# Three kinds of change to a graph kernel: read nodes ordered by level, ends fetched as one row of history, and the deepest rounds in TensorE

### What is the reference?

```python
def step(f, _):                                   # layer 0, ten times
    up = jnp.maximum(f[edge_dst] - f[edge_src], 0.0) * sqrt_w
    inf_norm = jax.ops.segment_max(up, edge_src, num_segments=n)
    inf_norm = jnp.maximum(inf_norm, 0.0)
    return (f + inf_norm, None)
out, _ = jax.lax.scan(step, signal, None, length=10)
...
x = _layernorm(x + out, axis=-1)
...
feat_src = feat * (out_deg ** (-0.5))[:, None]    # layer 1
msg = feat_src[src] + edgeFeat
agg = jax.ops.segment_sum(msg, dst, num_segments=N)
rst = (agg @ weight) * (in_deg ** (-0.5))[:, None] + bias
x = _layernorm(x + rst, axis=-1)
```

### What does the change do?

Three things change.

The nodes with active ends are no longer the classes AR1 and AR2 in the history. VectorE and TensorE find a level for each of them: a node of level 0 has only ends whose nine values are known once BR is done, a node of level 1 has ends in BR or level 0, and so on up to level 3; all deeper ones form a rest of 4 columns. To find the levels, GpSimd gathers the four last values of 71 columns of records (`tails`); TensorE, with one-hot tiles, looks up the flag of the node at each end, three times, and then its new place; 85 matmuls put the edge numbers and the history rows of the ends in level order. The records are then gathered in that order, in 100 columns instead of 88.

The rounds of a level need no exchange: each active end's row of nine values comes from `hist_d` in one gather, and the ten rounds of the level run in VectorE on end. The rest of 4 columns (11 columns of ends) fetches its ends outside the rest in the same way and takes the others in each of nine rounds from 11 matmuls. Only one store of the history is left for each block of a level; the tables `tab_d` are gone. For AU1 and AU2 the place in the history is looked up in TensorE too, in three passes over 108 columns.

The order of GpSimd's and VectorE's other work is laid around this: the x blocks and the records of BU, AU1 and AU2 stand between the levels. The path for inputs that do not fit the capacities stands later in the program; its condition now also holds when a level is too small.

The core of the diff:

```diff
+LEVELS = [[29, 8, 1], [16, 7, 2, 1, 1, 1, 1], [7, 3, 1, 1, 1], [4, 2, 1, 1, 1], [4, 2, 1, 1, 1, 1, 1]]
+REST = 4
+LEVEL_AT = [sum(lv[0] for lv in LEVELS[:g]) for g in range(len(LEVELS) + 1)]
+NA = LEVEL_AT[-1]
+OLD_NODES = CAPS[AR1][0] + CAPS[AR2][0]
+TAILS = CAPS[AR1][0] + COLS_OF[AR2]
...
+STEPS = [(0, 0, 10), (0, 10, 20), (0, 20, 29), (1, 0, 16), (2, 0, 7), (3, 0, 4)]
...
+            for it in range(HIST):
+                sp.wait_ge(s_ahead, it + 1)
+                sp.dma_start(hist_d.rearrange("(c p) f -> p c f", p=P)[:, 0:CAPS[BR][0], it * C:(it + 1) * C],
+                             f_read[:, NA:READ_COLS, :]).then_inc(s_hist, 16)
+            for b, (g, lo, hi) in enumerate(STEPS):
+                sp.wait_ge(s_cdone, b + 1)
+                at = CAPS[BR][0] + LEVEL_AT[g] + lo
+                sp.dma_start(hist_d.rearrange("(c p) f -> p c f", p=P)[:, at:at + hi - lo, :],
+                             own_b[b][:, :, 0:HW]).then_inc(s_cstored[b % 2], 16)
+            sp.wait_ge(s_cdone, len(STEPS) + 1)
+            sp.dma_start(hist_d.rearrange("(c p) f -> p c f", p=P)[:, CAPS[BR][0] + LEVEL_AT[REST]:READ_COLS, :],
+                         rest_out).then_inc(s_cstored[0], 16)
...
+            for c in range(TAILS):
+                nc.gpsimd.indirect_dma_start(
+                    tails[:, c, :], None, rec_d.rearrange("n (k f) -> (n k) f", f=4),
+                    bass.IndirectOffsetOnAxis(ap=e_tail[:, c:c + 1], axis=0),
+                    bounds_check=ROWS * (RW // 4) - 1, oob_is_err=False).then_inc(s_tails, 16)
...
+            def level_records(g):
+                for layer, n in enumerate(LEVELS[g]):
+                    for c in range(n):
+                        at = LEVEL_AT[g] + c
+                        nc.gpsimd.indirect_dma_start(
+                            rec[:, level_cols(g, layer) + c, :], None, rec_d,
+                            bass.IndirectOffsetOnAxis(ap=e_full[:, layer, at:at + 1], axis=0),
+                            bounds_check=ROWS - 1, oob_is_err=False).then_inc(s_level[g], 16)
+            def ends_from_history(target, index, landed, cols=READ_COLS):
+                nc.gpsimd.indirect_dma_start(target, None, hist_d[0:P * cols],
+                                             bass.IndirectOffsetOnAxis(ap=index, axis=0),
+                                             bounds_check=P * cols - 1, oob_is_err=False).then_inc(landed, 16)
+            def level_histories(b):
+                g, lo, hi = STEPS[b]
+                known = CAPS[BR][0] + LEVEL_AT[g]
+                pool.wait_ge(s_cfill, FILLED.index(b) + 1)
+                for c in range(hi - lo):
+                    at = LEVEL_AT[g] + lo + c
+                    ends_from_history(own_b[b][:, c, C:OWN], i_full[:, 0, at:at + 1], s_cgot[b % 3], known)
+                if more_b[b] is not None:
+                    m = 0
+                    for layer in range(1, len(LEVELS[g])):
+                        for c in range(LEVELS[g][layer]):
+                            at = LEVEL_AT[g] + c
+                            ends_from_history(more_b[b][:, m, :], i_full[:, layer, at:at + 1], s_cgot[b % 3], known)
+                            m += 1
+            def history(b):
+                h = b % 2
+                pool.wait_ge(s_fill, b + 1)
+                for col, n, at in gathered_layers(b):
+                    for c in range(n):
+                        ends_from_history(hist_b[h][:, at + c, :], unread_index(col + c), s_hgot[h])
...
+            records(BR, 0, COLS_OF[BR])
+            bu = [(BU, c) for c in range(COLS_OF[BU])]
+            fill_in(bu, 20)
+            pool.wait_ge(s_full, 1)
+            for g in range(len(LEVELS)):
+                level_records(g)
+            pool.wait_ge(s_hist, HIST * 16)
+            level_histories(0)
+            level_histories(1)
+            fill_in(bu, 14)
+            level_histories(2)
+            fill_in(bu, 12)
+            for b in range(3):
+                pool.wait_ge(*block_stored(b))
+            level_histories(3)
+            fill_in(early_au, 36)
+            pool.wait_ge(*block_stored(3))
+            level_histories(4)
+            fill_in(bu, 20)
+            pool.wait_ge(*block_stored(4))
+            level_histories(5)
+            fill_in(bu, 20)
+            pool.wait_ge(*block_stored(5))
+            pool.wait_ge(s_cfill, FILLED.index(6) + 1)
+            for c in range(NRE):
+                ends_from_history(rest_in[:, c, :], rest_at[:, c:c + 1], s_cgot[0],
+                                  CAPS[BR][0] + LEVEL_AT[REST])
+            fill_in(early_au, len(early_au))
+            fill_in(bu, len(bu))
+            pool.wait_ge(s_restd, 1)
+            fill_in(late_au, len(late_au))
+            for h in range(2):
+                pool.wait_ge(s_resd[h], 16 * (NB // 2 + (1 if h == 0 else 0)))
+            pool.wait_ge(s_made, 1)
+            new_rows(BR)
+            pool.wait_ge(s_made, 2)
+            for c in range(NA):
+                put_row(level_col_of(c))
+            pool.wait_ge(*block_stored(6))
+            pool.wait_ge(s_auidx, 1)
+            history(0)
+            history(1)
+            pool.wait_ge(s_made, 3)
+            new_rows(BU, 0, 50)
+            history(2)
+            new_rows(BU, 50)
+            for b in range(3, len(UN_BLOCKS)):
+                history(b)
+            for b, (k, lo, hi) in enumerate(UN_BLOCKS):
+                pool.wait_ge(s_made, 4 + b)
+                new_rows(k, lo, hi)
...
-            def round_of(it):
-                for k, n in ((AR2, COLS_OF[AR2]), (AR1, CAPS[AR1][0])):
-                    for c in range(COL0[k], COL0[k] + n):
-                        nc.gpsimd.indirect_dma_start(rec[:, c, 0:C], None, tab_d[it], read_index(c),
-                                                     bounds_check=P * HC - 1, oob_is_err=False).then_inc(s_round[k], 16)
...
-            for it in range(HIST):
-                if it == 0:
-                    for k in (AR1, AR2):
-                        pool.wait_ge(s_rec[k], COLS_OF[k] * 16)
-                for k in (AR1, BR):
-                    pool.wait_ge(s_tab[k], (1 + it) * 16)
-                round_of(it)
-                if it < HIST - 1:
-                    for k, c in fillers[len(fillers) * it // (HIST - 1):len(fillers) * (it + 1) // (HIST - 1)]:
-                        records(k, c, c + 1)
...
+            def turn_ends(t, n, parts):
+                for q, (c0, c1) in enumerate(quads(n)):
+                    if c0 in parts:
+                        hots.n += 1
+                        pe.wait_ge(s_hot, hots.n)
+                    if q >= 8:
+                        pe.wait_ge(s_hcopy, turned_ends.n - 7)
+                    for c in range(c0, c1):
+                        at = q % 8 * SIDE + (c - c0) * P
+                        mm = nc.tensor.matmul(ps_all[:, at:at + P], t["hot"][:, c, :], ident_h, start=True, stop=True)
+                    turned_ends.inc(mm)
...
+            def look_up(t, n, *tables):
+                wants.n += 1
+                pe.wait_ge(s_want, wants.n)
+                pe.wait_ge(s_hcopy, turned_ends.n)
+                for b, (c0, c1) in enumerate(batches(n)):
+                    if b >= 2:
+                        pe.wait_ge(s_used, looks.n - 1)
+                    for c in range(c0, c1):
+                        at = (b % 2 * 4 + (c - c0) // 8) * SIDE + (c - c0) % 8 * OLD_NODES
+                        for k, table in enumerate(tables):
+                            mm = nc.tensor.matmul(ps_all[:, at:at + OLD_NODES], t["turned"][:, c, :], table,
+                                                  start=k == 0, stop=k == len(tables) - 1)
+                    looks.inc(mm)
+            turn_ends(ar_t, TAILS, (0, 24, 48))
+            for k in range(3):
+                look_up(ar_t, TAILS, flag_h[k])
...
+            look_up(ar_t, TAILS, slot_hi, slot_lo)
+            pe.wait_ge(s_put, 1)
+            nc.tensor.matmul(ps_small[:, 128:132], ones2, faults2, start=True, stop=True)
+            for c in range(OLD_NODES):
+                nc.tensor.matmul(ps_put[:, 0:2 * NA], put_p[:, c, :], put_v0[:, c, :], start=c == 0, stop=c == OLD_NODES - 1)
+            for layer, (tile, nodes) in enumerate(((put_v1, PUT_NODES1), (put_v2, PUT_NODES2))):
+                for n, c in enumerate(nodes):
+                    nc.tensor.matmul(ps_put[:, (layer + 1) * 2 * NA:(layer + 2) * 2 * NA], put_p[:, c, :], tile[:, n, :],
+                                     start=n == 0, stop=n == len(nodes) - 1)
+            nc.tensor.matmul(ps_put_high, put_p[:, CAPS[AR1][0], :], put_v3.rearrange("p a b -> p (a b)"),
+                             start=True, stop=True).then_inc(s_putok, 1)
+            pe.wait_ge(s_rhot, 1)
+            for j in range(NRE):
+                t = nc.tensor.transpose(ps_rest[:, j * P:(j + 1) * P], rest_hot[:, j], ident[:])
+            t.then_inc(s_rturn, 1)
+            for it in range(1, ITERATIONS):
```

(210 more changed lines are left out.)

991 lines of the change are left out of this document (647 added, 344 removed).

### What did one profiled run look like?

One profiled execution on the slowest core, in us unless ns is written; L12 is line 12 of the kernel. 1 busy time (PEld: TensorE's weight loads), 2 busy tenths in 40 slices (PEclk: granted clock), 3 DMA queues, 4 the chain that ended last, 5 costly groups with the idle time before them and its releaser, 6 DMA issues.

```text
span 3768.2 us, 15748 instructions
## 1 busy us (share of the span) xinstructions
PE 357.0 (9%) x2106; PEld 321.1 (9%) x2106; DVE 2227.2 (59%) x4080; ACT 108.9 (3%) x209; POOL 2816.2 (75%) x2687
## 2 busy tenths in 40 slices
PE   1100000000100000000000000000000000355455
PEld 1000000000000000000000000000000000355444
DVE  9888888979711143366565984116630360477778
ACT  0000000000000000000000000010100000011111
POOL 7777777777767777777777877777777777777771
PEclk9999999999999999999999999999999999766677
DMA  2122212139222155333333111022011112455553
GB/s 40 22 33 33 32 23 28 22 57 29 23 33 47 26 128 122 54 114 113 107 103 97 32 33 34 11 34 68 24 49 44 38 30 56 107 132 149 130 140 100
DMA packets 446101, 235.02 MB, mean 62 GB/s; under 512 B 332104, under 2 KB 403967, under 8 KB 444840
## 3 DMA queue, kind: packets, MB, share of 16 engines
q1 hardware_dynamic: 268094, 95.48, 12.7%
q0 software_dynamic: 87328, 74.02, 11.5%
q10 hardware_dynamic: 90570, 64.49, 7.2%
HBM read 126.98 MB, written 110.93 MB: 63 GB/s over the span
## 4 chain that ended last, share of the span: by engine, by line
POOL 49%; issue 16%; DVE 3%; DMA 1%; POOLq 1%; PE 0%; SPq 0%; DVEq 0%
POOL arena L874 18%; POOL arena L864 10%; POOL arena L936 9%; POOL x_d L887 9%; POOL arena L882 3%; DVE arena L2042 1%; DVE arena L2038 1%; DMA tab_d<-arena 1%; POOLq L874 0%; PE ps_all L1139 0%; POOLq L864 0%; DMA arena<-tab_d,arena 0%; DMA rec_d<-arena 0%; POOLq L936 0%; DVE arena L1947 0%
## 5 line engine op out<-in xcount | busy, mean ns | idle before, releaser
L805 POOL DMA_INDIRECT arena<-in_x_dram,arena x784 | 800.3, 1021 | 261.9 <-issue 255.4
L874 POOL DMA_INDIRECT arena<-tab_d,arena x639 | 696.5, 1090 | 194.7 <-issue 194.7
L864 POOL DMA_INDIRECT arena<-rec_d,e_idx x429 | 460.4, 1073 | 152.1 <-issue 133.8
L936 POOL DMA_INDIRECT arena<-x_d,arena x392 | 410.0, 1046 | 128.5 <-issue 128.5
L887 POOL DMA_INDIRECT x_d<-arena x323 | 329.7, 1021 | 98.5 <-issue 98.5
L1769 DVE TENSOR_TENSOR ps_all<-arena 128x640 f32<-128x640 f32 (+6 forms) x101 | 108.9, 1079 | 436.6 <-DMA arena<-hist_d,arena 254.0
L1139 PE MATMUL ps_all<-arena 128*128 128x128 f32 x1176 | 233.4, 386 | 170.6 <-DVEq L2046 170.6
L1139 PEld LDWEIGHTS ps_all<-arena 128*128 128x128 f32 x1176 | 223.8, 296 | 181.6 <-issue 171.7
L1117 PE MATMUL ps_all<-ident,arena 128*128 128x128 f32 x98 | 23.2, 407 | 2259.6 <-DVEq L2009 2259.6
L1117 PEld LDWEIGHTS ps_all<-ident,arena 128*128 128x128 f32 x98 | 17.7, 211 | 2263.3 <-issue 2142.3
L1935 DVE TENSOR_TENSOR ps_all<-arena,ps_all 128x1664 f32<-128x1664 f32 x9 | 17.1, 1896 | 299.5 <-DMA arena<-tab_d,arena 299.5
(11 more groups left out here) (262 smaller groups left out, 1557.6 us busy)
## 6 DMA issues: line engine op xcount, KB each, us to landing
x_d<-arena ACTq DMA_DIRECT2D x48, 520.0 KB, 2.8
arena<-x_d SPq DMA_DIRECT2D x48, 520.0 KB, 4.0
arena<-in_x_dram,arena POOLq DMA_INDIRECT x784, 2.4
rec_d<-arena ACTq DMA_DIRECT2D x14, 896.0 KB, 10.3
arena<-in_x_dram ACTq DMA_DIRECT2D x48, 256.0 KB, 2.8
out_dram<-arena ACTq DMA_DIRECT2D x48, 256.0 KB, 2.6
arena<-tab_d,arena POOLq DMA_INDIRECT x639, 2.4
tab_d<-arena SPq DMA_DIRECT2D x9, 1120.0 KB, 4.7
```

What stands on the lines that cost most here:

```text
L805: nc.gpsimd.indirect_dma_start(hidden[h][:, c, a * C:(a + 1) * C], None, x, bass.IndirectOffsetOnAxis(ap=gx[:, a, g * GC + c:g * GC + c + ...
L864: nc.gpsimd.indirect_dma_start(rec[:, c, :], None, rec_d, bass.IndirectOffsetOnAxis(ap=e_idx[:, c:c + 1], axis=0), bounds_check=ROWS - 1, ...
L874: nc.gpsimd.indirect_dma_start(rec[:, c, 0:C], None, tab_d[it], read_index(c), bounds_check=P * HC - 1, oob_is_err=False).then_inc(s_round ...
L936: nc.gpsimd.indirect_dma_start(got[h][:, c, :], None, x1_d[0:N], bass.IndirectOffsetOnAxis(ap=src_g[:, at:at + 1], axis=0), bounds_check=N ...
```

### How long did it take before?

| | |
|---|---|
| time, median of 3 runs | 3759.59 us (3758.79 to 3763.58) |
| span of the profiled execution | 3768.2 us |
| GpSimd (POOL) busy | 2816.2 us, 75% of the span |
| VectorE (DVE) busy | 2227.2 us, 59% |
| TensorE (PE) busy | 357.0 us, 9% |
| ScalarE (ACT) busy | 108.9 us, 3% |
| indirect DMA instructions of GpSimd | 784 for edge ends, 429 for records, 639 in the rounds, 108 from the history, 323 scatters, 392 for layer 1 |

### What did the forecast say?

GpSimd's indirect DMA issues were taken to bound the kernel from the end of the sort to the last gather. 3760 - 644 (463 fewer issues) + 275 (new waits) = 3391 us; predicted 3390 us, between 3300 and 3490.

### Faster or slower?

Run time went down by 13.2%.

The changed kernel takes 3266.74 us (median of 4 runs, 3265.57 to 3269.14) against 3761.59 us before; the ratio is 0.8684, 95% interval 0.8672 to 0.8696. The forecast was 3390 us, 3300 to 3490.

The account below looks back on a forecast made before the run.

Parts of the forecast that it names:

- waits of GpSimd for VectorE and stores: From the sort to the last gather: GpSimd would newly wait for VectorE, now ahead of it no longer, 275 us in all.
- What bounds the kernel: From the end of the sort, about 1081 us, to the last gather: GpSimd's indirect DMA issues bound, and VectorE waits.
- The count: Indirect DMAs: 639 round gathers go; 71 tails, 12 record columns, 91 rows and 2 scatters come: 463 fewer, worth 644 us.
- The price of an issue: Each indirect DMA in the rounds costs busy time plus gap, (696.5 + 194.7)/639 = 1.39 us.
- Longer rows should cost no more to issue: Gathers of longer rows: issue cost stays, since the history's gathers cost 1.39 us already.
- for the level order, ahead of the gathers of records in that order: Lookups and placing end near 1395 us, GpSimd's tails and 103 records near 1325: 70 us of wait.
- for the end of BR's rounds: BR's rounds shrink from 22.7 us to about 16, leaving about 15 us of wait open.
- for the three blocks of level 0: At level 0, its three blocks leave GpSimd 60 us of new waits.
- for levels 1 to 3: At levels 1 to 3, GpSimd gets new waits of about 20 us each.
- for BU's rounds, ahead of its scatters: BU's ten rounds before its scatters leave GpSimd 50 us of new waits.
- for the last blocks: The last blocks add some 20 us of new waits.
- The way to a slower kernel: 24 x pairs stretch from 15.45 to over 31 us, queued with wider gathers: 380 us more, about 3775 us; slower, chance 0.03.

### Why was the prediction wrong in size and right in direction?

The forecast was 3391 us, 369 us less; measured were 3266.74 us, 495 us less. The main cause of the measured outcome is the number of GpSimd's indirect DMAs, 463 fewer at 1.30 us from start to start, in an order of work that no longer ties them to VectorE's rounds. That they are the bound is shown, for the stage of the scatters, by 325 scatters added to the kernel after, which cost 424 us, 1.31 us each. Ahead of that stage the trace shows it: between the sort and the last stage GpSimd waits 65 us in all, and the rest of its idle time is the 0.3 us in front of each issue. That the order belongs to it is shown by the kernel before with 459 of its round gathers left out: it gained only 320 us of 597, as GpSimd then waited 303.0 us for the table stored after each round. The table gives the account for the stretch between the sort and the last stage. Its measured side comes from the profiled executions before and after, whose spans differ by 504.5 us, where the median times differ by 494.9 us. "Disturbance" is the time that is left over when 1.30 us for each issue and the waits are taken off:

| | forecast | measured |
|---|---|---|
| 463 fewer issues | -644 us, at 1.39 us | -602 us, at 1.30 us |
| more disturbance of the issues that are left | 0 | +43 us (115 to 158 us) |
| waits of GpSimd for VectorE and stores | +275 us | +57 us (18 to 75 us) |
| sum | -369 us | -502 us |

**What bounds the kernel.** The step said that GpSimd's issues bound it from the end of the sort to the last gather. Right, before and after.

**The count.** 463 fewer issues were forecast, and the trace has 1036 instead of 1499.

**The price of an issue.** The step priced the removed ones at the mean of the old rounds, 1.39 us. That mean held 0.09 us of disturbance: the gathers' mean was 1090 ns where an undisturbed one takes 1.00 us. This part does not leave with the gather, as long as GpSimd issues on end: VectorE's work stays and holds up whichever issue comes next (158 us of disturbance in the kernel after, 160 us with 325 scatters more). The undisturbed price, 1.30 us, is the right one for a change in the count, and 1.31 us is what the added scatters cost.

**"Longer rows should cost no more to issue".** Right as far as it went: the gathers of rows of 1152 bytes took 1.31 us from start to start in the stretch from 2364 to 2527 us, where VectorE was busy 68 of 163 us. What was missed, a term of 43 us put at nothing, is the new VectorE work itself: the one-hot and placing tiles are made by instructions with two inputs in on-chip memory (SBUF), and single issues took up to 8.24 us beside them. In the trace 18 issues are held up beside instructions of the lookups and the placing, nearly all with two SBUF inputs; they were busy for 65.6 us, where 18 undisturbed ones take 18 us. That an instruction with two SBUF inputs holds up the issues was shown by a run on other work, BU's and AU's rounds, which the kernel before has too: with one input of their widest subtraction moved to PSUM, at the same length of the instruction, the kernel took 3235.28 us instead of 3266.74 us.

**The waits, the step that failed.** The step added 275 us of new waits of GpSimd for VectorE and its stores. For the same six places 64.8 us was measured. This term, 210 us too large, is what put the time below the range; the removed issues, priced 42 us too high, and the disturbance, put at nothing, pulled the other way:

| place | forecast | measured |
|---|---|---|
| for the level order, ahead of the gathers of records in that order | 70 us | 16.6 us |
| for the end of BR's rounds | 15 us | 0 |
| for the three blocks of level 0 (a buffer fill 9.1 us, the store 4.8 us) | 60 us | 13.9 us |
| for levels 1 to 3 (19.7, 10.8 and 0 us) | 60 us | 30.5 us |
| for BU's rounds, ahead of its scatters | 50 us | 0 |
| for the last blocks | 20 us | 3.8 us |

The plainest error behind it was a store. A BR round took 22.7 us before, 13.2 us of it waiting for two stores, one to the table and one to the history. The step saw rightly that now only the last addition of a round waits for the store, but its 16 us a round is what comes out if the store still lands after 13.2 us, with 2.5 us for the addition ahead of it. In the kernel after, with one store a round and another layout of the history, 9.96 us passed from the end of one addition to the start of the next, and a round took 12.45 us: ten rounds in 125 us instead of 160 us. The lookups and the placing took about 110 us of VectorE's time, not 140. Both errors run on: the level order was ready at 1359 us instead of 1395 us, and the rounds saved another 35 us, so VectorE left BR about 70 us ahead of the forecast. And GpSimd was later than forecast, at 1343 us instead of 1325 us when it came to wait for the level order, since its issues were disturbed while VectorE made the lookups: time by which an issue is dearer is no longer there as a wait behind it.

The forecast gave no times of start and end for the levels and BU's rounds, so how its misses there, 46, 30 and 50 us, split between the early start and their own lengths is not shown.

**The deepest levels in TensorE.** The forecast gave them no wait of their own. Right: with the exchange in TensorE left out of the nine rounds, 68 us of VectorE's time, the kernel took 3265.83 us, 1 us less. VectorE waited 82.20 us instead of 11.71 us for the next records.

**The way to a slower kernel.** It was that the x pairs, two blocks of plain normalization each, stretch from 15.5 to over 31 us. It did not happen: between the lookups and levels they took 15.3 to 17.6 us, as most did before.

What is not shown by a run of its own: how much of the 43 us of added disturbance comes from the lookups and the placing. The 18 issues beside them account for 47.6 us in the trace, which fits, but no kernel was run with these tiles moved.

### What carries over to other kernels?

When an engine issues on end, price a removed instruction at its undisturbed spacing, here 1.30 us and not the mean of 1.39 us, and expect the rest of that mean to fall on its neighbours. A cut in count pays only as far as the chain that fed it is shorter too: 459 fewer issues gave 320 us in the old order, where 597 us of issue time had gone. And where GpSimd issues indirect DMAs on end, let one input of VectorE's widest two-input instructions come from PSUM: it gave 31.5 us here, for 8.7 us more of VectorE's busy time (2474.7 instead of 2466.0 us), while GpSimd bounds the kernel.

### What did the runs show of the hardware?

VectorE's TENSOR_TENSOR with both inputs in SBUF holds up GpSimd's indirect DMA instructions: 1.60 us instead of 0.98 us beside the 128x1408 subtraction of BU's rounds, 3.07 to 4.29 us beside the one-hot tiles of the first lookups, 8.24 us beside a 128x7424 one of 7.89 us. With one input of the subtractions in PSUM the scatters from 2075 to 2225 us (91 of them) took 0.99 us in the mean, where in the kernel after (92) they had taken 1.25 us. In the lookups at 1222 to 1245 us, TENSOR_TENSOR with one input in PSUM and TENSOR_REDUCE with its one input in SBUF, up to 2.09 us each, left the issues at 1.0 us.

The Trainium skill, "SBUF — State Buffer", section "Who interferes with whom", states that a VectorE instruction with two SBUF inputs contends with a GpSimd instruction that reads SBUF, through a shared read interface. The traces agree, with the numbers above. The same section tells of a probe in which a tensor_tensor did not stall DMA, and infers as the reason that descriptor generation needs the write interface, not the read interface that tensor_tensor takes. Here, where GpSimd's instructions are indirect ones with their indices in SBUF, the measurement says otherwise: 114 issues instead of 96 went through in the same 150 us once one input was in PSUM.

TensorE's granted clock stood at 0.50, the lower of its two levels (1.2 GHz), through 2075 to 2640 us of the kernel after, where TensorE did no work; ahead of it came short bursts of lookups and of matmuls for the rest of 4 columns. In the kernel before, without those bursts, it stood at 1.00 there, and TensorE did no work either. The 198 matmuls of the rest had a median of 421 ns, and VectorE waited 35.9 us for them; with their exchange left out the kernel took 1 us less, so they cost the kernel next to no time at the clock they had.
